# Order changes in two attention stages of a decoder kernel: one copy, one set of low parts, four row transposes, and sums from GpSimd to VectorE

### What does this kernel compute?

```python
x = x + _L0_attn_ref(_layernorm(x), ...)              # a state-space (Mamba) layer
x = x + _L0_xattn_ref(_layernorm(x), ctx, ctx, ...)   # cross-attention, rotary, mask
x = x + _L0_ffn_ref(_layernorm(x), ...)               # quantised linear
x = x + _L1_attn_ref(_layernorm(x), ...)              # causal self-attention
x = x + _L1_xattn_ref(_layernorm(x), ctx, ...)        # cross-attention, RMS-normed heads
x = x + _L1_ffn_ref(_layernorm(x), ...)               # quantised linear
```

```python
# self-attention
q, k = _apply_rotary(q, cos, sin), _apply_rotary(k, cos, sin)
scores = jnp.einsum('bqhd,bkhd->bhqk', q, k) * scale
probs = jax.nn.softmax(jnp.where(causal, scores, min), axis=-1)
out = jnp.einsum('bhqk,bkhd->bqhd', probs, v) @ wo
# cross-attention, layer 0: x * cos + rot * sin on q and k (the sum of two products)
# cross-attention, layer 1: xf * rsqrt(mean(xf * xf) + EPS) * w on every head of q and k
```

### What was edited?

Edits of order or place; no arithmetic is changed. In both cross-attentions the transposes of normed rows 4 to 7 stand between the query part and the key/value part of the first projection, where they stood behind the whole of it; and the sum of the rotated parts (layer 0) or the product with the norm factors (layer 1) runs on VectorE, behind `split_probs`, where it ran on GpSimd. In self-attention the copy of the turned probabilities of step c = 1 stands between the fourth and the fifth exponential of c = 2, where it stood at the start of c = 3; the low parts of the next weights are made a step later on VectorE; and the last of these weights is prepared in step 2 of the last round and not in step 1.

```diff
@@ cross_attention, TensorE, project
                     for c in range(KT):
                         three_products(nc, ps_qkv[:, 0:GD], q_hi[:, c, tok], q_lo[:, c, tok], wq_hi[buffer][:, c],
                                        wq_lo[buffer][:, c], c == 0, c == KT - 1)
+                    if isinstance(n, int) and n == 0:
+                        norm.turn(pe, range(B // 2, B))
@@ cross_attention, TensorE, step
                         project(n, i, s)
-                    if isinstance(n, int) and n == 0:
-                        norm.turn(pe, range(B // 2, B))
@@ cross_attention, GpSimd
-                    pool.wait_ge(s_rms, n + 1)
-                    pool.wait_ge(s_freed, n + 1)
-                    pool.wait_ge(s_T, n)
-                    nc.gpsimd.tensor_tensor(qk[:]..., scaled[:]..., over(rms[:], 2, DH), ALU.mult).then_inc(s_qk, 1)
-
-                def add_rotated(n):
-                    pool.wait_ge(s_freed, n + 1)
-                    pool.wait_ge(s_T, n)
-                    nc.gpsimd.tensor_tensor(qk[:], scaled[:], rotated[:], ALU.add).then_inc(s_qk, 1)
@@ cross_attention, VectorE
+                def scale_by_norm(n):
+                    dve.wait_ge(s_rms, n + 1)
+                    dve.wait_ge(s_freed, n + 1)
+                    dve.wait_ge(s_T, n)
+                    nc.vector.tensor_tensor(qk[:]..., scaled[:]..., over(rms[:], 2, DH), ALU.mult).then_inc(s_qk, 1)
+
+                def add_rotated(n):
+                    dve.wait_ge(s_freed, n + 1)
+                    dve.wait_ge(s_T, n)
+                    nc.vector.tensor_tensor(qk[:], scaled[:], rotated[:], ALU.add).then_inc(s_qk, 1)
...
                         split_probs(n - 2)
+                    if has(n):
+                        scale_by_norm(n) if layer == 1 else add_rotated(n)
                     if has(n - 3):
                         add_output(n - 3, s - 3)
@@ self_attention
-        NEXT = [(B - 1, 2), (B - 1, 3), (B, 0), (B, 1)]
+        NEXT = [(B - 1, 2), (B - 1, 3), (B, 0), (B, 2)]
@@ self_attention, ScalarE
                     for j in range(HT):
+                        if c == 2 and j == HT // 2 and has(n - 1, N):
+                            take_probs(n - 1)
                         nc.scalar.activation(masked[c % 2][:, j, :], masked[c % 2][:, j, :], ACT.Exp,
...
-                    if has(n - 2, N):
+                    if has(n - 2, N) and not (c == 3 and has(n - 1, N)):
                         take_probs(n - 2)
@@ self_attention, VectorE
-                    if next_weight(b, c) is not None:
-                        split_next_weight(*next_weight(b, c))
+                    if c > 0 and next_weight(b, c - 1) is not None:
+                        split_next_weight(*next_weight(b, c - 1))
+                    if isinstance(b, int) and c == 0 and next_weight(b - 1, KT - 1) is not None:
+                        split_next_weight(*next_weight(b - 1, KT - 1))
```

More of the change, by code:

```diff
@@ L990, in norm_factors @@
                     nc.gpsimd.tensor_tensor(rms[:], rms[:], power[:].to_broadcast([P, G + 1]), ALU.pow).then_inc(s_rms, 1)
-                    pool.wait_ge(s_rms, n + 1)
-                    pool.wait_ge(s_freed, n + 1)
-                    pool.wait_ge(s_T, n)
-                    nc.gpsimd.tensor_tensor(qk[:].rearrange("p (h d) -> p h d", d=DH),
-                                            scaled[:].rearrange("p (h d) -> p h d", d=DH), over(rms[:], 2, DH),
-                                            ALU.mult).then_inc(s_qk, 1)
-                def add_rotated(n):
-                    pool.wait_ge(s_freed, n + 1)
-                    pool.wait_ge(s_T, n)
-                    nc.gpsimd.tensor_tensor(qk[:], scaled[:], rotated[:], ALU.add).then_inc(s_qk, 1)
                 def step(i, s):
                     n = i * PAIR + s
-                    if has(n):
-                        norm_factors(n) if layer == 1 else add_rotated(n)
+                    if has(n) and layer == 1:
+                        norm_factors(n)
                     if layer == 0:
@@ L1079, in weigh_heads @@
                     nc.vector.tensor_tensor(scaled[:, GD:QK], ps_qkv[:, GD:QK], head_w[:, 1, :], ALU.mult).then_inc(s_freed, 1)
+                def scale_by_norm(n):
+                    dve.wait_ge(s_rms, n + 1)
+                    dve.wait_ge(s_freed, n + 1)
+                    dve.wait_ge(s_T, n)
+                    nc.vector.tensor_tensor(qk[:].rearrange("p (h d) -> p h d", d=DH),
+                                            scaled[:].rearrange("p (h d) -> p h d", d=DH), over(rms[:], 2, DH),
+                                            ALU.mult).then_inc(s_qk, 1)
+                def add_rotated(n):
+                    dve.wait_ge(s_freed, n + 1)
+                    dve.wait_ge(s_T, n)
+                    nc.vector.tensor_tensor(qk[:], scaled[:], rotated[:], ALU.add).then_inc(s_qk, 1)
                 def add_output(n, s):
```

### What did one profiled run look like?

The page is one execution under the profiler, slowest core; times in us unless marked ns, Lnnn a source line. Parts: engine busy times, 40 slices in busy tenths (PEclk is TensorE's granted clock), DMA queues, the critical chain, the costliest instruction groups (busy, mean ns, idle before and its releaser), DMA issues. The chain is left out here.

```text
span 3395.4 us, 60077 instructions
## 1 busy us (share of the span) xinstructions
PE 3181.6 (94%) x20043; PEld 2662.3 (78%) x20043; DVE 2333.5 (69%) x4196; ACT 1966.1 (58%) x4199; POOL 830.7 (24%) x948
## 2 busy tenths in 40 slices
PE   6899999999999999999979999998698799999996
PEld 5788878888887888888768888886465688888885
DVE  7567676666766767676667777778777566666665
ACT  5677767777676767667644444443377444444442
POOL 0222132312223221232343323332111122222220
PEclk9999999999999999999989999999799899999998
DMA  2211111011111101110121011010200110000101
GB/s 81 72 29 46 40 42 32 26 42 41 41 41 35 36 29 47 35 46 29 47 64 38 32 33 32 32 36 1 73 1 0 34 32 32 32 32 32 42 4 47
DMA packets 112673, 124.21 MB, mean 37 GB/s; under 512 B 10513, under 2 KB 68258, under 8 KB 112370
## 3 DMA queue, kind: packets, MB, share of 16 engines
q1 hardware_dynamic: 112370, 120.30, 11.6%
HBM read 113.98 MB, written 6.29 MB: 35 GB/s over the span
## 5 line engine op out<-in xcount | busy, mean ns | idle before, releaser
L2369 DVE SCALAR_TENSOR_TENSOR mb_conv<-mb_padded,mb_conv_w,mb_conv 128x512 f32<-128x512 f32 x480 | 359.5, 751 | 97.7 <-ACT mb_conv L2208 55.3
L315 PE MATMUL mb_ps_x<-held_ctx_hi,held_wide_hi 128*128 128x256 f32 x1024 | 302.2, 295 | 11.6 <-ACT mb_gate L2238 11.6
L1903 POOL TENSOR_TENSOR mb_hid<-mb_hid,mb_dt 128x512 f32<-128x512 f32 x128 | 133.4, 1048 | 640.9 <-ACT mb_hid L2229 640.9
L316 PE MATMUL mb_ps_x<-held_ctx_lo,held_wide_hi 128*128 128x256 f32 x1024 | 290.0, 283 | 0.0
L317 PE MATMUL mb_ps_x<-held_ctx_hi,held_wide_lo 128*128 128x256 f32 x1024 | 289.7, 283 | 0.0
L944 ACT ACTIVATE xa_probs<-xa_masked,xa_softmax 128x128 f32<-128x128 f32 x512 | 199.8, 391 | 124.0 <-DVE xa_softmax L1117 124.0
L315 PE MATMUL mb_ps_x<-held_ctx_hi,mb_wx_hi 128*128 128x512 f32 x640 | 266.4, 416 | 4.2 <-PEq L162 4.2
L937 ACT ACTIVATE xa_o_hi<-xa_ps_o 128x512 fp32r<-128x512 f32 x128 | 76.6, 599 | 311.8 <-PE xa_ps_o L317 311.7
L317 PE MATMUL mb_ps_x<-held_ctx_hi,mb_wx_lo 128*128 128x512 f32 x640 | 253.4, 396 | 0.0
L316 PE MATMUL mb_ps_x<-held_ctx_lo,mb_wx_hi 128*128 128x512 f32 x640 | 252.7, 395 | 0.0
L1914 POOL TENSOR_TENSOR mb_squares<-mb_squares 128x256 f32<-128x256 f32 x128 | 123.2, 963 | 513.2 <-ACT mb_squares L2259 513.1
(11 more groups left out here) (415 smaller groups left out, 9389.9 us busy)
## 6 DMA issues: line engine op xcount, KB each, us to landing
held_raw_a<-L_attn_in_proj_w SPq DMA_DIRECT2D x144, 256.0 KB, 2.7
held_raw_kv<-L_attn_out_proj_w SPq DMA_DIRECT2D x64, 256.0 KB, 3.1
held_raw_a<-L_xattn_wq SPq DMA_DIRECT2D x8, 1024.0 KB, 5.3
held_raw_a<-L_xattn_wo SPq DMA_DIRECT2D x8, 1024.0 KB, 5.2
held_raw_a<-L_xattn_Wq SPq DMA_DIRECT2D x8, 1024.0 KB, 5.4
held_raw_a<-L_xattn_Wo SPq DMA_DIRECT2D x8, 1024.0 KB, 5.3
mb_segment<-mb_sum_rows SPq DMA_DIRECT2D x256, 8.0 KB
mb_segment<-mb_sum_cols SPq DMA_DIRECT2D x256, 8.0 KB
```

Of the source, the lines that this page charges most:

```text
L315: nc.tensor.matmul(dst, a_hi, b_hi, start=first, stop=False)
L316: nc.tensor.matmul(dst, a_hi, b_lo, start=False, stop=False)
L1903: nc.gpsimd.tensor_tensor(rows, rows, over(dt[:, b, heads_of], 2, PH), ALU.mult).then_inc(s_hdt, 1)
L2369: nc.vector.scalar_tensor_tensor(out=conv[:, part, :], in0=padded[:, part, j:j + P], scalar=taps[j], in1=conv[:, part, :], op0=ALU.mult, o ...
```

### How fast was the old version?

| | |
|---|---|
| median of 3 runs | 3399.35 us (3396.98 to 3400.51) |
| the profiled execution's own time | 3397.12 us, span 3395.4 us |
| busy in that span | PE 3181.6 us (94%), DVE 2333.5 us (69%), ACT 1966.1 us (58%), POOL 830.7 us (24%) |
| mean granted TensorE clock | 0.978 |

### What was expected?

TensorE was taken to bound both cross-attentions, with most gain expected in self-attention's gaps. Terms of 7.7, 2 and 2.4 us summed to about 12 us, so 3399.35 becomes 3387.3 us; eight times in ten within 3382 to 3394 us.

### Did it help?

Run time went down by 0.93%.

| | before | after |
|---|---|---|
| median | 3399.02 us (3396.98 to 3400.51, 4 runs) | 3368.09 us (3363.10 to 3369.47, 4 runs) |
| ratio to before | | 0.9907, 95% interval 0.9895 to 0.9919 |
| span of the profiled execution | 3395.4 us | 3367.7 us |

The change saves 30.9 us (0.9%). Forecast were about 12 us, and 3382 us as the lower end of the range.

A forecast was written before the change was run, and what follows sets the result against it.

The forecast's parts named there:

- Work moved between other engines there gains nothing: Both cross-attentions: TensorE, busy 598 of 613 us and 627 of 634 us, bounds them; such moves gain nothing unless delaying TensorE.
- 0 us for the sums: Cross-attention steps: the operation added on VectorE, about 0.85 us, is absorbed by slack there and counts for 0.
- The busy share: Cross-attentions: TensorE's busy time, 598 of 613 us and 627 of 634 us, taken to show that it bounds them.
- The copy among the exponentials, 7.7 us: Self-attention loop: the earlier copy of turned probabilities on ScalarE takes 1.1 us off each of seven waits of 1.40 us.
- The low parts of the next weights, 2 us: End of self-attention: making them a step later removes VectorE's 2.54 us wait for a weight's high part; 2 us counted.
- The row transposes, 2.4 us: Each cross-attention's start: transposes ahead of key/value products bring forward the chain behind TensorE's 3.71 us idle, 1.2 us per layer.
- The slack for the added operation, 1.19 us a step in layer 1: VectorE waits 0.43 us for the output and 0.76 us for the scores, absorbing the added operation's 0.85 us.
- The strongest way to the other side: Added VectorE operation delays softmax 0.2 us in 128 steps: 26 us against 12 gained, 3413 us; slower by over 0.2%: 0.05.

### Why was the prediction wrong?

The main cause of the measured outcome is a gain that the forecast held at nothing, beside two that it had too small. In the traces steps 2 to 60 of layer 0's cross-attention take 10.0 us less, because VectorE's addition of the mask no longer meets the low parts of weights that GpSimd makes. The self-attention loop takes 9.5 us less, because the copy of the turned probabilities no longer waits behind the last exponential. At the end of self-attention the last-but-one output comes 5.6 us sooner, because VectorE's waits for high parts of weights no longer stand in front of its work.

With one move put back in the changed kernel, it took 11.3 us more (sums on GpSimd), 8.1 us (copy of the probabilities), 7.4 us (both parts of the next weights' preparation) and 4.4 us (row transposes): 31.2 us together, against 30.9 us that the change saves. That the two agree so closely is luck. Each of the four is uncertain by some 6 us, and measured from the kernel before on the same chip, where the change saves 30.9 us, they are 12.4, 9.1, 8.4 and 6.3 us, 36.2 together.

**"Work moved between other engines there gains nothing", and 0 us for the sums: this step failed.** The prediction took TensorE in layer 0's cross-attention for full because it was busy 598 of 613 us, and asked only whether the added operation on VectorE would cost something. It didn't ask what GpSimd's departing operation had held up. GpSimd makes low parts of weights in five of eight steps, and its sum of 1.57 us stood in front of them. They ran into the moment when VectorE adds the mask, an operation with two operands in SBUF. In the step shown below the addition took 1.17 us instead of 0.69 (it took 0.95 to 1.26 us in 36 of the 37 steps where it was long), the softmax came later, and TensorE waited for the probabilities. The timelines show one of the long steps, 9.92 us, and the same one after the change, 9.54 us, by the starts of the transposes, before and after:

```profile
1928.13 0.71 PE L791 MATMUL xa_ps_T<-ident_sb,xa_qk 128*128 128x128 f32 x5
1938.05 0.71 PE L791 MATMUL xa_ps_T<-ident_sb,xa_qk 128*128 128x128 f32 x5
```

```profile
1936.68 0.71 PE L793 MATMUL xa_ps_T<-ident_sb,xa_qk 128*128 128x128 f32 x5
1946.22 0.71 PE L793 MATMUL xa_ps_T<-ident_sb,xa_qk 128*128 128x128 f32 x5
```

Over 58 steps this is 10.0 us (564.4 to 554.4). With the sums alone back on GpSimd these steps took 564.6 us. With the sums on VectorE, but GpSimd's low parts held back so that they run into the mask addition, they took 578.5 us and the kernel 3393.8 us: so the overlap costs the time, and not the place of the sum. The steps say the same: 22 of the 58 take 9.46 to 9.53 us whether the sum is on GpSimd (before) or on VectorE with the low parts held, and 52 take 9.45 to 9.57 us after the change. In the cross-attention of layer 1 VectorE makes the low parts itself and applies the mask in one operation on the scores in PSUM, and the steps hardly moved (614.1 and 612.9 us). The Trainium skill ("SBUF — State Buffer", section "SBUF: two separate sides") says that VectorE and GpSimd share one pair of ports as an exclusive lock, and that a VectorE operation with two inputs in SBUF blocks fully while a GpSimd operation that reads SBUF has it. The traces agree: all 37 mask additions that took over 0.8 us before the change, and all 36 in the kernel with the low parts held back, end 0.54 to 0.55 us after an operation of GpSimd, however long before its end they had begun.

**The busy share was read as if it were full use.** The same 100 us (2100 to 2200) of layer 0's cross-attention, before and after:

```profile
2100.00:2200.00 100.00, 99.21 (x575) 85.86 (x575) 72.68 (x135) 44.88 (x134) 31.96 (x24) 1.00 0.08 27
```

```profile
2100.00:2200.00 100.00, 100.00 (x594) 87.81 (x594) 83.94 (x148) 46.25 (x139) 20.40 (x14) 1.00 0.09 27
```

Busy time rises by 0.8%, the number of matmuls by 3.3% and the weight loads' time by 2.3%; steps 2 to 60 together are 1.8% shorter. So waits of that size don't show in the busy time, whose records overlap. The Trainium skill ("Perfetto Trace Analysis", section "Identifying the Most-Contended Engine") says that the matmul busy share is not a good measure of how close a kernel is to its limit, and names the share of peak arithmetic and the weight loads' share instead. These two lines agree with it.

**The copy among the exponentials, 7.7 us: right in mechanism, a little small.** The prediction took 1.1 us off each of seven sequences. Measured are about 1.3 us for each of the last five (25.49 to 25.66 us before, 24.23 us after), 9.5 us for all seven in the traces, and 8.1 us in the timed runs with the copy put back.

**The low parts of the next weights, 2 us: mis-sized.** This term of the sum was too small. Only the first of VectorE's waits for a high part (2.54 us) was read. There were four, 12.2 us in all, two more of them 3.73 and 5.36 us long, in front of work that self-attention's end waits for. After the change 1.9 us are left. With the low parts and the last weight's place put back the kernel took 7.4 us more, with the low parts alone 6.4 us more.

**The row transposes, 2.4 us: the mechanism was right.** The wait before the second projection fell from 3.71 to 2.37 us in layer 0 and from 2.83 to 2.09 us in layer 1, 2.1 us together. Put back, the transposes cost 4.4 us in the timed runs, too uncertain to say that 2.4 was wrong. At the same place the sums on VectorE cost something: with the sums back on GpSimd the start to step 2 of layer 0 took 34.7 us, and with them on VectorE 36.5. The forecast had no such term; what lengthens the start stays open.

**The slack for the added operation, 1.19 us a step in layer 1: right.** There it took 0.83 us, where 0.85 was estimated, the steps kept their length, and VectorE's wait for the scores fell from 46.9 us in 62 times to this row of the kernel after:

```profile
DVE xa_masked L1113 <- PE xa_ps_s L846: 30.4, 35, 0.9
```

**The strongest way to the other side** (the added operation holds up the softmax, 26 us lost) didn't come about; the softmax came earlier. A faster kernel was given 0.83, and it came. The range, from 3382 us on, missed 3368.09 us: it left no room for a gain outside the waits that had been read.

### What carries over to other kernels?

When an operation leaves an engine, follow what stood behind it in that engine's list: the low parts on GpSimd that started earlier were worth more than the operation itself. Look for single operations whose median duration is well above their shortest (here 1002 against 691 ns), and see which engine runs beside them. And where a kernel takes a step out of several identical waits at a stage's end, add up all of them from the list of waits, and not only the one that the timeline happens to show (12.2 us in four here, against the 2.54 us of the first).

### What did the runs show of the hardware?

A VectorE operation with two operands in SBUF isn't done before a GpSimd operation on SBUF that began ahead of it is. All 73 slow mask additions of two kernels, the one before and the one that held GpSimd's low parts back until they met the mask addition, end 0.54 to 0.55 us after GpSimd's operation, whether they last 0.95 or 1.52 us. VectorE operations with one operand in PSUM aren't held up: 35 additions to the residual and 35 first mask operations of the kernel before ran beside GpSimd's low parts and took 0.69 us each, as elsewhere. GpSimd is held up in turn. In the kernel after, the sum on VectorE meets the low parts (GpSimd first, then VectorE):

```profile
1929.66 3.12 POOL L999 TENSOR_TENSOR xa_wq_lo<-held_raw_a,xa_wq_hi 128x512 fp32r<-128x512 f32 x2 [6.42 <-ACT xa_wq_hi L907]
```

```profile
1929.96 1.68 DVE L1080 TENSOR_TENSOR xa_qk<-xa_scaled,xa_rotated 128x640 f32<-128x640 f32 x1
```

The sum takes 1.68 us, and 0.82 us where nothing runs beside it; the two low parts take 3.12 us and not 2.54. Nearly all steps take 9.45 to 9.57 us, those with this meeting (35 of 64) like those without it: VectorE would else wait for TensorE's output and scores there.

The granted TensorE clock can differ at one place between two executions of the same code. Near the end of self-attention TensorE waited 4.79 us before the change, and from then to the last output the granted clock was 0.50 and 0.55, near the lower level of 1.2 GHz:

```profile
2647.80:2655.80 8.00, 6.65 (x52) 5.05 (x52) 3.03 (x12) 2.31 (x4) 1.88 (x2) 0.50 0.01 2
2655.80:2664.50 8.70, 5.22 (x14) 3.55 (x12) 2.02 (x4) 1.23 (x2) 0.00 (x0) 0.55 0.00 0
```

After the change it was 1.00 in the last 16 us up to that output, the upper level of 2.4 GHz:

```profile
2620.70:2628.70 8.00, 5.58 (x63) 4.40 (x62) 5.29 (x16) 6.68 (x26) 1.71 (x2) 1.00 0.00 0
2628.70:2636.70 8.00, 5.11 (x39) 3.44 (x37) 2.68 (x4) 2.79 (x5) 0.00 (x0) 1.00 0.01 2
```

But in the kernel with the low parts of layer 0 held back, whose self-attention is that of the changed kernel, the last 12 us up to that output show this:

```profile
2651.00:2659.00 8.00, 5.58 (x37) 3.98 (x36) 2.67 (x4) 3.33 (x5) 0.00 (x0) 0.53 0.01 2
2659.00:2663.00 4.00, 3.99 (x12) 2.83 (x10) 0.00 (x0) 0.00 (x0) 0.00 (x0) 0.65 0.00 0
```

From the last-but-one output to the last it took 17.0 us at a mean clock of 0.70, as did the kernels with the sums or the rows put back; the changed kernel took 13.8 us at 1.00, and the kernel before 16.8 us at 0.53. So of the 8.6 us that the traces of before and after show for the end of self-attention, the 5.6 us up to the last-but-one output go with the order of the instructions, and the other 3.0 us may be the clock of one execution. What put it at the one level or the other stays open.
